# Gate and up weights loaded with rows of 3072 bytes, and a shorter run of warm-up products in front of the attention

## The chip, the cores and the metric

The kernel runs on one core of a Trainium2 chip. The time is device microseconds from start to end of one execution; the median of three executions counts. The core's engines work side by side and wait for each other through semaphores: PE (matrix products; PEld is its weight load), DVE (vectors), ACT (activations), POOL (here mostly indirect transfers) and SP (issues transfers only). Transfers run on 16 DMA engines that all queues share: q1 is SP's queue, q10 is ACT's, q0 is POOL's.

## The reference

One macaron block on x of 2048 tokens (4 x 512) by 512 channels, all in float32. The two feed-forwards have the same weights:

```python
x = x + 0.5 * ffn(layernorm(x))
x = x + attention(layernorm(x))      # 16 heads, rotary, its own layernorm, plus its input
x = x + 0.5 * ffn(layernorm(x))

def ffn(x):                          # 64 experts, 6 of them per token, 192 hidden channels each
    topk_w, topk_ids = grouped_topk(sigmoid(x @ gate_w), bias)
    h = silu(buf @ w_gate) * (buf @ w_up)      # buf: an expert's tokens; w_gate, w_up: 64 x 512 x 192
    y = combine(topk_w, h @ w_down)            # w_down: 64 x 192 x 512
    return y + (silu(x @ ws_gate) * (x @ ws_up)) @ ws_down
```

## The kernel before

The program has three stages: feed-forward 1 (0 to about 404 us in the trace), attention (to about 935 us), feed-forward 2 (to the end). In each feed-forward the router chooses the tokens, and an expert takes at most 96 of them (CAP). The experts are worked on in 32 pairs (q = 0 to 31); a pair is one stage of the loop in `pe_experts`.

For a pair, POOL gathers the tokens' rows from DRAM (`gather`, L1347, 96 rows of 2304 bytes for each expert). PE transposes them (L369), ACT copies them to bufT, and PE multiplies them with the gate and up weights (`pe_gate_up`, L386, 96 products). ACT and DVE make h, PE multiplies with the down weights (`pe_down`, L402, 12 products), DVE scales the result with the routing weight into osb (L1113). POOL then adds osb to the tokens' rows in DRAM by an accumulating indirect transfer (`scatter`, L1371, 96 rows of 2048 bytes). Even experts add into one array (ya_d, in feed-forward 2 the output) and odd ones into another (yb_d, yc_d). A scatter waits until the one before it into the same array has landed (`scattered`). There are eight osb tiles, so the down products can run four pairs ahead of the scatters.

POOL's order is written out in `pool_experts`: in each step two gathers, for a pair three steps ahead, then the even and the odd scatter of a pair two steps back. Each instruction of POOL waits in that order. After the scatter of pair 26 no gather is left.

The weights of a pair lie in one of eight places of a ring (NR = 8): tile gu, 128 partitions by [4, 4, 192] floats (four kinds, expert by gate or up; four blocks c of 128 channels; 192), and tile wd, 128 by [3, 512]. A partition holds four neighbouring rows of a weight matrix, so its part of gate or up of one expert is 4 x 192 floats = 3072 neighbouring bytes in DRAM and in gu. `load_up` (L1455) moves them in four transfers of 384 KB: first the blocks c = 0, 1 of gate and of up, then c = 2, 3, so a row of a transfer has 1536 bytes. `load_down` moves wd in three transfers of 256 KB with rows of 2048 bytes. Each transfer adds 16 to the semaphore of the ring place; `loaded(f, x, n)` is the value after n transfers per filling, and PE waits for it.

SP issues in the order of `sp` and `sp_experts`: seven or eight places are filled before the experts begin, and then the loads of pair q wait until pair q - 8 has been multiplied. After the last load of feed-forward 1, SP fetches attention weights (wqr, L1512); DVE prepares them (L966) between its work for pairs 30 and 31.

After the last product of feed-forward 1, PE multiplies constants (`pe_busy`, L572, 128 x 272 products, their result is not used), waits for the last scatters, and goes on with six more in `pe_attention`; then it transposes the first normalized tiles ZH (`pe_atile`, L431). DVE and ACT meanwhile load x from ya_d and yb_d, take its statistics (L1126 to L1141, L764 to L766) and make ZH (L1148); after the transposes ACT makes xF (L775), DVE xT (L1156), and PE projects (L462).

Of the kernel before, what the change touches and what calls it, by code (L numbers as in the profile page):

```python
# [32 lines left out]
NR, NB, NO = 8, 6, 8  # L33
# [26 lines left out]
def loaded(f, x, n):  # L60

    q, r = x // 2, x // 2 % NR
    times = (E // 2 - 1 - r) // NR + 1
    return 16 * n * (times * f.n + q // NR + 1)
# [8 lines left out]
def macaron_kernel(nc, X_in, ln_w, ln_b, W_in, W_out, gate_w, bias, w_gate, w_up, w_down,  # L73
# [4 lines left out]
    with ExitStack() as ctx:  # L78
# [7 lines left out]
        def sem(name):  # L86
            return ctx.enter_context(nc.semaphore(name))
# [11 lines left out]
        def bank(i):  # L99
            return ps[i // 2][:, i % 2, :]  # L100
# [66 lines left out]
        s_gu = [sem(f"s_gu{r}") for r in range(NR)]  # L167
# [85 lines left out]
        def scattered(e, f, x):  # L253

            e.wait_ge(s_out[x % 2], 16 * (E // 2 * f.n + x // 2 + 1))
# [15 lines left out]
        def pe_tile(e, f, i):  # L271
            e.wait_ge(f_xn, 16 * f.n + i + 1)
            if f.n == 0 and i == 0:
                e.wait_ge(s_c, 32)
            bk = turn(e, (f.n, "xT", i), f_xT, 16 * f.n + i + 1)
            for c in range(4):
                t = e.transpose(bk[:, 128 * c:128 * c + 128], f.xn[i % len(f.xn)][:, 128 * c:128 * c + 128], ident)
            t.then_inc(f_tr, 1)

        def pe_logits(e, f, i):  # L280
            e.wait_ge(f_xT, 16 * f.n + i + 1)
            if i == 0:
                e.wait_ge(s_gw, 16 * (f.n + 1))
            for c in range(4):
                t = e.matmul(bank(4 + i // 8)[:, 64 * (i % 8):64 * (i % 8) + 64],  # L285
                             f.xnT[:, c, 128 * i:128 * i + 128], f.gw[:, c, :], start=(c == 0), stop=(c == 3))
            if i == NT - 1:
                t.then_inc(f_lg, 1)

        def pe_shared_up(e, f, gq, parts=(0, 1, 2)):  # L290
            gate, up, x = f.wsgu[:, 0, :, :], f.wsgu[:, 1, :, :], f.xnT[:, :, S * gq:S * gq + S]
            bg, br, bu = f.ups[gq]
            if bg == 4:

                e.wait_ge(f_sc, f.n + 1)
            elif gq:
                e.wait_ge(f_hs, 4 * f.n + f.ups[:gq].count(f.ups[gq]) + (gq == 3))
            e.wait_ge(s_fw, 80 * (f.n + 1))
            e.wait_ge(f_xT, 16 * f.n + 4 * gq + 4)
            if 0 in parts:  # L300
                for c in range(4):
                    t = e.matmul(bank(bg), gate[:, c, 0:128], x[:, c, :], start=(c == 0), stop=(c == 3))
            if 1 in parts:
                for c in range(4):
                    for w, o in ((gate, 0), (up, 64)):
                        t = e.matmul(bank(br)[o:o + 64, :], w[:, c, 128:F], x[:, c, :], start=(c == 0), stop=(c == 3),
                                     tile_position=(0, o), skip_group_check=True)
            if 2 in parts:
                for c in range(4):
                    t = e.matmul(bank(bu), up[:, c, 0:128], x[:, c, :], start=(c == 0), stop=(c == 3))  # L310
                t.then_inc(f_up, 1)
# [33 lines left out]
        def pe_route(e, f):  # L345
            pe_shared_up(e, f, 0, (1, 2) if f.n else (2,))
            pe_shared_up(e, f, 1)
            pe_shared_up(e, f, 2, (0,) if f.n else (0, 1))
            pe_keys(e, f)
            pe_shared_up(e, f, 2, (1, 2) if f.n else (2,))  # L350
            pe_shared_down(e, f, 0)
            pe_shared_down(e, f, 1)
            pe_shared_up(e, f, 3)
            pe_shared_down(e, f, 2)
            if f.n:
                pe_first(e, f)
            pe_shared_down(e, f, 3, (0,))
            if not f.n:
                pe_first(e, f)
            pe_shared_down(e, f, 3, (1,))  # L360
# [12 lines left out]
        def pe_gate_up(e, f, q):  # L373
            gu = f.ring[q % NR][0]
            e.wait_ge(f_bTs, 64 * f.n + 2 * q + 2)
            e.wait_ge(s_gu[q % NR], loaded(f, 2 * q, 4))
            if q >= 2:
                e.wait_ge(f_h, 32 * f.n + q - 1)
            else:
                e.wait_ge(f_hs, 4 * f.n + 4)  # L380
            for m in range(2):
                bk = ps[1 + q % 2 * 2][:, m, :]
                for j in range(3):
                    for c in range(4):
                        for k in range(2):
                            t = e.matmul(bk[64 * k:64 * k + 64, CAP * j:CAP * j + CAP], gu[:, 2 * k + m, c, j:F:3],  # L386
                                         f.bufT[(2 * q + k) % 4][:, c, :], start=(c == 0), stop=(c == 3),
                                         tile_position=(0, 64 * k), skip_group_check=True)
                t.then_inc(f_gu, 1)
# [23 lines left out]
        def pe_experts(e, f):  # L413
            pe_ready(e, f)
            for st in range(E // 2 + 2):
                if st < E // 2:
                    for x in (2 * st, 2 * st + 1):
                        pe_turned(e, f, x)
                if 0 <= st - 1 < E // 2:
                    pe_gate_up(e, f, st - 1)  # L420
                if st >= 2:
                    pe_down(e, f, st - 2)
# [142 lines left out]
        def pe_fill(e):  # L565
            filled.append(1)
            bk = turn(e, ("fill", len(filled)), a_fill, len(filled))
            e.matmul(bk[:, 0:C_N], ident, cst[:, :], start=True, stop=True).then_inc(a_fill, 1)

        def pe_busy(e, n):  # L570
            for _ in range(n):
                e.matmul(bank(2)[:, 0:C_N], ident, cst[:, :], start=True, stop=True)  # L572
# [67 lines left out]
        def pe_warm(e, n):  # L640
            for _ in range(n):
                e.matmul(bank(7), X[:, 0, 0:128], X[:, 0, :], start=True, stop=True)

        def pe(e):
            e.wait_ge(s_x[0], 16)
            pe_warm(e, 6)
            for g in range(4):
                for i in range(4 * g, 4 * g + 4):
                    pe_tile(e, f1, i)
                    if i:  # L650
                        pe_logits(e, f1, i - 1)
                if g == 0:
                    pe_shared_up(e, f1, 0, (0, 1))
            pe_logits(e, f1, NT - 1)
            pe_route(e, f1)
            pe_experts(e, f1)
            e.wait_ge(f_h, E // 2)
            pe_busy(e, 45)
            for r in range(2):
                scattered(e, f1, E - 2 + r)  # L660
            turned.clear()
            pe_attention(e)
            pe_tile(e, f2, 12)
            pe_tile(e, f2, 13)
            pe_logits(e, f2, 12)
            pe_tile(e, f2, 14)
            pe_logits(e, f2, 13)
            pe_fill(e)
            pe_fill(e)
            pe_logits(e, f2, 14)  # L670
            pe_tile(e, f2, 15)
            pe_logits(e, f2, 15)
            pe_route(e, f2)
            pe_experts(e, f2)
# [775 lines left out]
        def load(e, f, q):  # L1450

            load_up(e, f, q)
            load_down(e, f, q)

        def load_up(e, f, q):  # L1455
            gu = f.ring[q % NR][0]
            x = slice(2 * q, 2 * q + 2)
            for c in (slice(0, 2), slice(2, 4)):
                for m, w in enumerate((w_gate, w_up)):
                    e.dma_start(gu[:, m::2, c, :], w[x].rearrange("x (p c) f -> p x c f", c=4)[:, :, c, :]).then_inc(s_gu[q % NR], 16)  # L1460

        def load_down(e, f, q):
            wd = f.ring[q % NR][1]
# [133 lines left out]

        block = ctx.enter_context(nc.Block())
        block.tensor(pe)
        block.sync(sp)  # L1600
        block.scalar(act)
# [23 lines left out]
```

## Time and profile before

| | us |
|---|---|
| median of 3 runs (1312.18 to 1315.88) | 1313.1 |
| the profiled execution, own time | 1316.83 |
| its span, first to last instruction | 1315.0 |
| PE busy | 1199.3 (91%) |
| POOL busy | 526.3 (40%) |
| queue q1, share of the 16 DMA engines over the span | 51.2% |
| queue q0, share | 19.3% |
| mean granted clock of PE | 0.964 |

Times in the trace count from the first instruction. A share of the DMA engines can exceed 1 a little, since an engine's records overlap. The page counts 180972 packets; a packet is here one row of a transfer or one semaphore update of 4 bytes ("under 512 B"). In a timeline row the bracket at the end gives how long the engine stood idle before and what ended that.

### The profile page before, as it was taken

How to read it: one execution, taken by the hardware profiler on the slowest of the kernel's cores; microseconds unless marked ns; L12 is line 12 of the kernel's file. 1: busy time of each engine (PE TensorE's matmuls, PEld its weight loads, DVE VectorE, ACT ScalarE, POOL GpSimd, SP SyncE). 2: the span in 40 equal slices, each digit the busy share in tenths (PEclk: the TensorE clock that was granted, in tenths of full speed). 3: DMA queues.
4: the chain of work that ended last, by engine and by line, in shares of the span. 5: the costliest groups of instructions: out<-in, count | busy, mean ns of one | idle time of the engine just before them, and what ended most of it. 6: DMA issues, size and time to landing. Idle time of an engine off the chain costs nothing.

```text
span 1315.0 us, 26511 instructions
## 1 busy us (share of the span) xinstructions
PE 1199.3 (91%) x10352; PEld 789.8 (60%) x10352; DVE 614.9 (47%) x1198; ACT 508.3 (39%) x1303; POOL 526.3 (40%) x417
## 2 busy tenths in 40 slices
PE   7998999999779889999999999999999999998770
PEld 5535777776557655665565565564437777776650
DVE  7791222222125677777777866643790222221120
ACT  2222111111113467888788778761122111111100
POOL 0113655555531654443434433100104555655533
PEclk9998999999999889999999999999999999999895
DMA  9989999999988533233423342230959999999977
GB/s 335 396 277 295 322 322 319 315 308 322 308 230 243 159 87 76 66 81 81 125 70 81 107 103 66 81 141 37 370 190 341 320 322 321 315 311 311 314 179 134
DMA packets 180972, 288.73 MB, mean 220 GB/s; under 512 B 21488, under 2 KB 103792, under 8 KB 180848
## 3 DMA queue, kind: packets, MB, share of 16 engines
q1 hardware_dynamic: 144928, 214.73, 51.2%
q0 software_dynamic: 23808, 57.69, 19.3%
q10 hardware_dynamic: 12112, 14.61, 3.2%
q8 instruction: 83, 1.36, 0.4%
q14 instruction: 41, 0.34, 0.1%
HBM read 210.15 MB, written 55.57 MB: 202 GB/s over the span
## 4 chain that ended last, share of the span: by engine, by line
PE 61%; DVE 13%; DMA 12%; issue 5%; ACT 4%; POOL 2%; SPq 1%; ACTq 0%; DVEq 0%; POOLq 0%
PE ps L386 15%; PE ps L402 9%; PE ps L462 5%; PE ps L504 4%; PE ps L516 4%; PE ps L482 4%; DMA out<-osb,tok 4%; DMA ya_d<-osb,tok 3%; DMA buf<-xn_d,tok 3%; PE ps L530 3%; PE ps L369 2%; PE ps L444 2%; PE ps L285 2%; PE ps L572 2%; DVE Mx L1200 2%
## 5 line engine op out<-in xcount | busy, mean ns | idle before, releaser
L386 PE MATMUL ps<-bufT,gu 128*64 128x96 f32 x6144 | 296.6, 258 | 20.0 <-issue 17.4
L386 PEld LDWEIGHTS ps<-bufT,gu 128*64 128x64 f32 x6144 | 286.6, 175 | 29.1 <-issue 18.3
L1200 DVE TENSOR_REDUCE Mx<-ps 128x1 f32<-128x512 f32 x256 | 170.8, 684 | 70.9 <-PE ps L482 64.6
L791 ACT ACTIVATE ps<-ps,Mx 128x512 f32<-128x512 f32 x256 | 175.4, 687 | 49.3 <-DVE Mx L1200 42.9
L402 PE MATMUL ps<-wd,h 64*96 64x512 f32 x768 | 182.5, 608 | 8.6 <-DVE osb L1113 8.3
L747 ACT COPY bufT<-ps 128x384 f32<-128x384 f32 x128 | 60.5, 477 | 312.7 <-PE ps L369 312.5
L806 ACT ACTIVATE PT<-ps 128x512 f32<-128x512 f32 x256 | 159.2, 623 | 50.7 <-PE ps L504 48.4
L1103 DVE TENSOR_TENSOR h<-sg,ps 128x288 f32<-128x288 f32 x64 | 29.1, 454 | 312.1 <-PE ps L386 312.1
L1347 POOL DMA_INDIRECT buf<-xn_d,tok x128 | 130.0, 1015 | 100.4 <-issue 57.5
L1113 DVE TENSOR_SCALAR osb<-ps,gt 96x512 f32<-96x512 f32 x128 | 89.9, 742 | 144.5 <-PE ps L402 144.5
L482 PE MATMUL ps<-St 96*128 96x512 f32 x252 | 117.3, 484 | 7.7 <-ACT ps L791 7.7
L402 PEld LDWEIGHTS ps<-wd,h 64*96 64x96 f32 x768 | 59.6, 161 | 84.3 <-issue 78.5
L504 PE MATMUL ps<-St 98*128 98x512 f32 x256 | 108.7, 425 | 1.5 <-ACT PT L806 1.5
L462 PE MATMUL ps<-xT,wqk 128*128 128x512 f32 x336 | 94.2, 403 | 3.1 <-DVE V L1165 3.1
L1184 POOL TENSOR_TENSOR t<-t,rp 128x512 f32<-128x512 f32 x30 | 38.6, 1285 | 115.7 <-DVE t L1172 115.6
L1371 POOL DMA_INDIRECT out<-osb,tok x32 | 46.7, 1460 | 92.5 <-DMA out<-osb,tok 59.5
L1371 POOL DMA_INDIRECT ya_d<-osb,tok x32 | 46.6, 1458 | 89.5 <-DMA ya_d<-osb,tok 62.2
L369 PEld LDWEIGHTS ps<-cst,buf 96*128 96x128 f32 x512 | 45.5, 142 | 59.7 <-issue 38.9
L1354 POOL TENSOR_SCALAR R<-PM 128x1024 f32<-128x1024 f32 x2 | 7.6, 3810 | 179.2 <-DVE PM L1056 179.2
L756 ACT ACTIVATE sg<-ps 128x288 f32<-128x288 f32 x64 | 26.3, 411 | 135.6 <-PE ps L386 135.6
L482 PEld LDWEIGHTS ps<-St 96*128 96x128 f32 x252 | 48.6, 193 | 48.5 <-ACT ps L791 26.1
L462 PEld LDWEIGHTS ps<-xT,wqk 128*128 128x128 f32 x336 | 65.1, 194 | 18.2 <-issue 3.4
(162 smaller groups left out, 1685.2 us busy)
## 6 DMA issues: line engine op xcount, KB each, us to landing
gu<-in_L_ffn_w_gate SPq DMA_DIRECT2D x128, 384.0 KB, 10.2
gu<-in_L_ffn_w_up SPq DMA_DIRECT2D x128, 384.0 KB, 12.0
wd<-in_L_ffn_w_down SPq DMA_DIRECT2D x192, 256.0 KB, 10.5
St<-HL SPq DMA_DIRECT2D x186, 128.0 KB, 2.4
qkr<-in_L_attn_W_in SPq DMA_DIRECT2D x28, 256.0 KB, 3.4
X<-in_L_attn_X SPq DMA_DIRECT2D x4, 1024.0 KB, 11.2
ya_d<-X SPq DMA_DIRECT2D x4, 1024.0 KB, 18.2
yb_d<-XN ACTq DMA_DIRECT2D x16, 256.0 KB, 2.6
```

Source lines behind the costliest of these rows:

```text
L369: t = e.transpose(bank(x % 2)[:, CAP * c:CAP * c + CAP], f.buf[x % NB][:, 128 * c:128 * c + 128], cst[0:CAP, C_ID:C_ID + CAP])
L386: t = e.matmul(bk[64 * k:64 * k + 64, CAP * j:CAP * j + CAP], gu[:, 2 * k + m, c, j:F:3], f.bufT[(2 * q + k) % 4][:, c, :], start=(c == 0) ...
L402: t = e.matmul(bank(4 + k)[0:CAP, :], f.h[q % 2][p, CAP * j:CAP * j + CAP], wd[p, j, :], start=(j == 0), stop=(j == 2), tile_position=(64 ...
L462: t = e.matmul(bk, w[:, x, c, k, :], xT[y][:, c, :], start=(n == 0), stop=(n == 11))
L482: e.matmul(bank((4, 5, 7)[n % 3]), d[0:96, 0, hl, 128 * qt:128 * qt + 128], d[0:96, 1, hl, :], start=True, stop=True).then_inc(a_sc, 1)
L504: e.matmul(bank(2 + j % 2), d[0:98, 1, hl, 128 * kt:128 * kt + 128], d[0:98, 0, hl, :], start=True, stop=True).then_inc(a_ST, 1)
L791: e.activation(bk, bk, ACT.Exp, bias=Mx[:, qt, hl:hl + 1], accum_out=Dn[:, qt, hl:hl + 1]).then_inc(a_den, 1)
L806: e.activation(PT[n % NP][:, :], bank(2 + j % 2), ACT.Exp).then_inc(a_exp, 1)
L1113: e.tensor_scalar(f.osb[x % NO][:, :], bank(4 + x % 2)[0:CAP, :], f.gt[:, x % 8:x % 8 + 1], None, ALU.mult).then_inc(f_ev, 1)
L1200: e.tensor_reduce(Mx[:, qt, hl:hl + 1], bank((4, 5, 7)[n % 3]), AX, ALU.max, negate=True).then_inc(a_max, 1)
L1347: e.indirect_dma_start(out=f.buf[x % NB][:, :], out_offset=None, in_=f.xn_d, in_offset=bass.IndirectOffsetOnAxis(ap=f.tok[:, x:x + 1], axi ...
L1371: e.indirect_dma_start(out=f.y[x % 2], out_offset=bass.IndirectOffsetOnAxis(ap=f.tok[:, x:x + 1], axis=0), in_=f.osb[x % NO][:, :], in_off ...
```

## The change

`load_up` moves gate and up of a pair in two transfers of 768 KB with rows of 3072 bytes, in place of four of 384 KB with rows of 1536 bytes. PE's wait counts two transfers per filling in place of four. The down weights stay in three transfers. The run of constant products after feed-forward 1 has 34 products in place of 45.

```diff
         def pe_gate_up(e, f, q):
             gu = f.ring[q % NR][0]
             e.wait_ge(f_bTs, 64 * f.n + 2 * q + 2)
-            e.wait_ge(s_gu[q % NR], loaded(f, 2 * q, 4))
+            e.wait_ge(s_gu[q % NR], loaded(f, 2 * q, 2))
...
             e.wait_ge(f_h, E // 2)
-            pe_busy(e, 45)
+            pe_busy(e, 34)
...
         def load_up(e, f, q):
             gu = f.ring[q % NR][0]
             x = slice(2 * q, 2 * q + 2)
-            for c in (slice(0, 2), slice(2, 4)):
-                for m, w in enumerate((w_gate, w_up)):
-                    e.dma_start(gu[:, m::2, c, :], w[x].rearrange("x (p c) f -> p x c f", c=4)[:, :, c, :]).then_inc(s_gu[q % NR], 16)
+            for m, w in enumerate((w_gate, w_up)):
+                e.dma_start(gu[:, m::2, :, :], w[x].rearrange("x (p c) f -> p x c f", c=4)).then_inc(s_gu[q % NR], 16)
```

On SP, the first loads of feed-forward 1 before (gu_108 and wd_109 are the ring place of pair 0, gu_110 that of pair 1; 128x2x384 is 128 partitions, two experts, 384 floats):

```order
L1460 DMA gu_108<-in_L_ffn_w_gate 128x2x384
L1460 DMA gu_108<-in_L_ffn_w_up 128x2x384
L1460 DMA gu_108<-in_L_ffn_w_gate 128x2x384
L1460 DMA gu_108<-in_L_ffn_w_up 128x2x384
L1466 DMA wd_109<-in_L_ffn_w_down 128x512 x3
L1460 DMA gu_110<-in_L_ffn_w_gate 128x2x384
L1460 DMA gu_110<-in_L_ffn_w_up 128x2x384
```

The same place now; the line numbers are one lower:

```order
L1459 DMA gu_108<-in_L_ffn_w_gate 128x2x768
L1459 DMA gu_108<-in_L_ffn_w_up 128x2x768
L1465 DMA wd_109<-in_L_ffn_w_down 128x512 x3
L1459 DMA gu_110<-in_L_ffn_w_gate 128x2x768
L1459 DMA gu_110<-in_L_ffn_w_up 128x2x768
```

Two issues stand for four, with the same bytes; the order of pairs and of the other transfers on SP is the same.

On PE, between feed-forward 1 and the attention (wd_123 is the last down weights, ZH_84 the first normalized tile), - is before and + is now:

```order
 L402 MATMUL ps<-wd_121,h_142 96x512 x6
 L402 MATMUL ps<-wd_123,h_143 96x512 x6
-L572 MATMUL ps<-cst_50 128x272 x51
+L572 MATMUL ps<-cst_50 128x272 x40
 L431 MATMUL ps<-cst_50,ZH_84 128x128 x4
 L572 MATMUL ps<-cst_50 128x272 x2
```

The 45 and the 6 of the attention stood as 51 in a row, now there are 40; nothing else on PE moves.

## Rows read from the trace of the kernel before

**Rows 1.** Stretches: length, PE, PEld, DVE, ACT, POOL busy (x), clock, DMA share, GB/s

```profile
119.00:231.00 112.00, 112.00 (x1682) 85.23 (x1679) 24.62 (x40) 20.66 (x71) 59.61 (x50) 1.00 1.07 323
290.00:371.00 81.00, 70.25 (x968) 52.64 (x969) 16.18 (x26) 13.09 (x44) 43.05 (x35) 0.96 1.08 318
```

**Rows 2.** Chain that ended last: start us, us, what

```profile
218.80 4.43 PE ps L386 x96
...
226.79 4.43 PE ps L386 x96
...
235.73 7.70 DMA ya_d<-osb,tok
244.29 7.61 DMA ya_d<-osb,tok
...
379.86 6.08 DMA wqr<-in_L_attn_W_in
...
396.15 23.57 PE ps L572 x102
...
1280.19 4.13 DMA yc_d<-osb,tok
```

**Rows 3.** Timeline, POOL: start us, us, engine, line, operation, names [idle before]

```profile
131.77 1.51 POOL L1371 DMA_INDIRECT ya_d<-osb,tok  x1 [5.43 <-DVE osb L1113]
...
136.66 1.01 POOL L1347 DMA_INDIRECT buf<-xn_d,tok  x1 [0.30 <-issue]
...
397.70 1.42 POOL L1371 DMA_INDIRECT ya_d<-osb,tok  x1 [3.35 <-DVE osb L1113]
...
1014.72 1.50 POOL L1371 DMA_INDIRECT out<-osb,tok  x1 [5.45 <-DVE osb L1113]
```

**Rows 4.** Timeline of the attention's head

```profile
414.11 1.00 DVE L1148 TENSOR_SCALAR ZH<-X,MV,RS 128x512 f32<-128x512 f32 x2
...
417.20 0.21 ACT L766 ACTIVATE sm<-sm 128x4 f32<-128x4 f32 x1
...
418.52 0.15 DVE L1141 SCALAR_TENSOR_TENSOR sm<-MV,RS 128x2 f32<-128x2 f32 x1
...
419.56 0.63 PE L431 MATMUL ps<-cst,ZH 128*128 128x128 f32 x4
...
420.23 2.90 ACT L775 ACTIVATE xF<-ps,lnb,lnw 128x128 f32<-128x128 f32 x8 [2.83 <-PE ps L431]
...
423.44 0.75 PE L431 MATMUL ps<-cst,ZH 128*128 128x128 f32 x4 [1.40 <-DVE ZH L1148]
```

**Rows 5.** Stretch of PE's last down products in feed-forward 1, columns as in rows 1

```profile
389.00:395.00 6.00, 3.77 (x10) 1.65 (x12) 2.08 (x4) 0.00 (x0) 2.84 (x2) 0.50 0.34 38
```

**Rows 6.** DMA in 950 to 952 us: gate and up rows of 1536 bytes alone

```profile
DMA packets 509, 0.74 MB, mean 368 GB/s; under 512 B 30, under 2 KB 509, under 8 KB 509
```

**Rows 7.** DMA in 924 to 926 us: the same rows

```profile
DMA packets 528, 0.76 MB, mean 381 GB/s; under 512 B 32, under 2 KB 528, under 8 KB 528
```

**Rows 8.** DMA in 10.5 to 12 us: mostly shared weights, rows of 3072 bytes

```profile
DMA packets 231, 0.62 MB, mean 414 GB/s; under 512 B 23, under 2 KB 23, under 8 KB 231
```

**Rows 9.** DMA in 870 to 872 us: shared weights of feed-forward 2, rows of 3072 bytes

```profile
DMA packets 225, 0.63 MB, mean 314 GB/s; under 512 B 20, under 2 KB 21, under 8 KB 225
```

**Rows 10.** DMA queues in 108 to 371 us: packets, MB, share of 16 engines

```profile
q1 hardware_dynamic: 37254, 57.88, 67.0%
q0 software_dynamic: 10203, 24.78, 39.2%
```

**Rows 11.** Timeline, SP: the last weight loads of either feed-forward

```profile
366.00 6.34 SPq L1466 DMA_DIRECT2D wd<-in_L_ffn_w_down  x6
...
1252.54 4.00 SPq L1466 DMA_DIRECT2D wd<-in_L_ffn_w_down  x6
```

**Rows 12.** DMA in 1016.2 to 1019.7 us, after the scatter issued at 1014.72

```profile
DMA packets 891, 1.30 MB, mean 371 GB/s; under 512 B 55, under 2 KB 890, under 8 KB 890
```

**Rows 13.** DMA in 1033.4 to 1036.9 us, after the scatter issued at 1031.96

```profile
DMA packets 764, 1.26 MB, mean 359 GB/s; under 512 B 78, under 2 KB 419, under 8 KB 763
```

## The prediction

> **What bounds the kernel now.** I read the table of stretches first. From 119 to 231 us PE is busy for 112.00 of 112 us, and from 290 to 371 for 70.25 of 81, while the DMA engines are full in both (1.07, 1.08) [rows 1]. The reader is to see that the transfers don't keep up: the ring, filled ahead, hides it at first, and late in the stage PE waits. The chain of waits comes second. From pair to pair it hangs on the scatter into ya_d, which holds the chain 7.70 and 7.61 us, with a start 8.56 us after the last one [rows 2]. In POOL's timeline the first scatter starts at 131.77; the one at 244.29 is the 13th after it, so a loop takes 112.52/13 = 8.66 us [rows 2, 3]. The scatter at 235.73 landed at 243.43 and the next began 0.86 us later [rows 2]. So two things bound a feed-forward: the bytes that the full DMA engines still have to move, and this loop, whose 7.6 us are mostly waiting in the same engines. Last comes the end of feed-forward 1: the attention weights wqr land at 385.94, and PE's constant products hold the chain for 23.57 us from 396.15 [rows 2].
>
> **Part 1, the warm-up products.** 51 products took 23.57 us [rows 2], 0.462 each; 11 fewer are 5.1 us. PE would reach the first transposes at 414.5 in place of 419.56, and ZH is there from about 414.6, half of its row of two [rows 4]. But ACT does the second statistics (to 417.41) ahead of xF in its order, and DVE ends its statistics at 418.67. So xF starts at 417.4 in place of 420.23, and all behind it moves by **2.8 us**, which I take. It can't be more than 5.1. It can be nothing: PE then stands idle from about 417.3 (two transposes, three products) to the third transposes, at 423.44 - 2.8 = 420.6, and PE behind a stall can run slowly: from 389 to 395, after a wait, its clock was 0.50 [rows 4, 5].
>
> **Part 2, the transfers.** Bytes, ring and order on SP stay; 128 issues of 768 KB stand for 256 of 384 KB, and PE's wait names the same bytes. SP is off the chain, so fewer issues count nothing. What changes is the row. Rows of 1536 bytes alone moved at 368 and 381 GB/s with the queue full [rows 6, 7]; rows of 3072 bytes at 414 [rows 8], and once at 314, just after an empty queue [rows 9]. Of a feed-forward's 32 pairs 24 are loaded while the experts run: 24 x 4 x 384 KB = 37.7 MB. That takes 102.6 or 99.1 us at the old rates and 91.2 at 414: a saving of 7.9 to 11.4 us; at 314 it would cost 17. The rows with a full queue are nearest, so I take 9.
>
> A rule of the Trainium skill would give less: in "DMA: Bandwidth & Descriptors", section "Why small descriptors are slow (HBM only)", each packet costs about three cycles beside one per 32 bytes, and joining pieces is worth it only up to 256 bytes. By it 51 cycles for 1536 bytes would become 49.5, 3%, about 3 us in place of 9 (an estimate from that page), and the sum below would end near 1302. The trace doesn't agree: the rates of rows 6 to 8 differ by 9 to 13%.
>
> The 9 us are not the gain yet. From 108 to 371 us the scatters and gathers of q0 took 39.2 of 106.2 parts of the engines' time, 0.37 [rows 10]. They keep their pace by the loop, so what q1 saves brings the end of the loads forward by 9/0.63 = 14.2 us: from 372.3 to 358.1 in feed-forward 1, from 1256.5 to 1242.3 in feed-forward 2 [rows 11]. Fewer scatters are done by then, and the rest runs with empty engines.
>
> **Part 3, the loop.** A scatter has 96 rows, six for each engine. If one row of q1 goes between two of them, and it grows from a mean of 1676 bytes (1024 of 1536, 384 of 2048) to 2633, each costs 957/25.9 = 37 ns more (414/16 = 25.9 GB/s an engine): 0.2 us, a loop of 8.85. With empty engines a scatter lands 4.13 us after its start [rows 2]; with the 0.86 that is a loop of 5.0, and I take 5.5, since wqr still moves. With two gathers in it POOL alone needs 131.77 to 137.67 and a gap, 6.2 [rows 3].
> - Feed-forward 1: at 358.1, (358.1 - 131.8)/8.85 = 25.6 loops are done. The scatter of pair 31 is 5.4 further, one at 6.2 and 4.4 at 5.5: 30.4 us, start at 388.5 in place of 397.70 [rows 3]: **9 us**. PE doesn't hold it up: what kept its last products is wqr, behind the loads on SP, and it moves with them.
> - Feed-forward 2: (1242.3 - 1014.7)/8.85 = 25.7 loops [rows 3], 5.3 left: 29.9 us, start at 1272.2, and of the odd one 1.8 later, 1274.0 in place of 1280.19 [rows 2]: **6 us**.
> - Bounds: without the 0.2 and with loops of 5.0 the two are 14 and 10 us. Below nothing they go if the loop grows (rivals).
>
> Loads ahead of the experts get shorter too; routing covers that, as PE starts on pair 0 from its gather.
>
> **Sum.** 2.8 + 9 + 6 = 17.8 us off the profiled execution's own 1316.8 is 1299. The median of the runs is 3.7 lower, so 1295.3; I say **1295**.
>
> **Rivals.**
> - A, the rows don't pay (20%). The engines are held by memory, not by rows: rows 9 show 3072-byte rows at 314 GB/s. Against it stand rows 8. Then the head alone is left: 1313.1 - 2.8 = 1310; with half of the rate's gain 1303.
> - B, the scatters wait longer (16%). The scatter issued at 1014.72 ended its issue at 1016.22, and in the 3.5 us after it 890 of 891 packets had under 2 KB [rows 12]: none of its rows, which have 2048 bytes, had moved. It stands behind what q1 has queued. If what stands ahead is a number of rows, the wait grows with the mean row, 3.5 x 957/1676 = 2.0 us, and the loop becomes 10.8. Loads: 263 us held 28 loops, so q0 needs 263 x 0.37/28 = 3.5 us a loop, and q1 263 x 0.63 - 9 = 157 us. T - 108 = 157 + 3.5 (T - 131.8)/10.8 gives T = 329, 18.3 pairs scattered; PE is at most four pairs ahead, and its 8.7 remaining stages take 8.0 us each (226.79 - 218.80 in rows 2), so its last down products end near 402 and the scatter starts near 404: 6 us late, and as much in feed-forward 2. 1313 + 12 - 3 = 1322. It decides from a loop of about 10 us on; below that the earlier end of the loads pays for it. Against it: in rows 12 (891 - 55)/16 = 52 rows for each engine passed in that time, nearly all of 1536 bytes, and beside the scatter of 1031.96, with mixed rows, (764 - 78)/16 = 43 in the same 3.5 us [rows 13]. The wait seems to be one of time, not of rows. The Trainium skill names the mechanism in "DMA: Bandwidth & Descriptors", section "Queues, rings and completion order": an engine takes queues in turn, a whole packet at a time, so a larger packet means a longer turn; by that rule B is the outcome. No run here shows its size.
> - C, both feed-forwards at the upper bound (8%): 1313 - 14 - 10 - 3 = 1286; the loop loses its wait as the ring refills sooner.
>
> **How the numbers follow.** The forecast has 56%, with a range of its own from 1286 to 1305 (the head at 0 or 5, the rate at 368 or 381, loops of 5.0 or 6.2). The range of 1284 to 1315 takes in C and A and leaves out most of B. A change under 0.3% (3.9 us) can't be told from none here. Faster: forecast 56, C 8, a fifth of A 4: 0.68. Same: the rest of A: 0.16. Slower: B, 0.16.
>
> **What would show it.** In the new profile: q1 above 390 GB/s where gate and up load alone; the last weight load issued near 358 and 1242; starts of the scatters into ya_d 8.6 to 8.9 us apart while loads run and 5 to 6 behind them; the last even one's start near 388 and 1272; 40 constant products in 18.5 us, and xF beginning 21 us after PE's last down products in place of 24. Wrong would be loops of 10 us or more (B), the same end of the loads (A), or a clock of 0.50 at the first transposes, which takes the head's term away.

## The result and the profile after

| | before | after |
|---|---|---|
| median of 20 runs each, us | 1315.45 | 1309.68 |
| ratio of after to before, 95% interval | | 0.9962 (0.9951 to 0.9974) |
| profiled execution, us (span) | 1316.83 (1315.0) | 1314.33 (1312.4) |

The change brought 5.0 us by the ratio of the means (5.8 between the medians), where 18 were forecast. The profiled execution of after was the slowest of its 20, so the stages are compared, not the ends. A feed-forward is measured here from the start of its first scatter to the start of its last even one; the attention lies between the two.

| stage, us | before | after | difference |
|---|---|---|---|
| start of the first scatter | 131.77 | 132.56 | +0.8 |
| feed-forward 1 | 265.93 | 263.09 | -2.8 |
| head, last even scatter to the first rotation (DVE L1172) | 33.86 | 31.74 | -2.1 |
| the rest of the attention | 583.16 | 586.10 | +2.9 |
| feed-forward 2 | 263.65 | 261.93 | -1.7 |
| behind it, to the end of the span | 36.63 | 36.99 | +0.4 |

The stretches of after, which answer to [rows 1] (length, PE, PEld, DVE, ACT, POOL busy, clock, DMA share, GB/s):

```profile
119.00:231.00 112.00, 112.00 (x1672) 85.23 (x1672) 24.62 (x40) 20.65 (x71) 58.21 (x48) 1.00 1.06 325
290.00:371.00 81.00, 72.81 (x1022) 52.51 (x1020) 16.73 (x27) 13.80 (x45) 42.51 (x34) 1.00 1.06 325
```

The reader is to see that the full engines move 325 GB/s in place of 323 and 318, not 9% more. SP's timeline answers to [rows 11]:

```profile
350.35 12.16 SPq L1465 DMA_DIRECT2D wd<-in_L_ffn_w_down  x6
362.55 11.98 SPq L1511 DMA_DIRECT2D wqr<-in_L_attn_W_in  x4
...
1236.46 11.61 SPq L1465 DMA_DIRECT2D wd<-in_L_ffn_w_down  x6
```

The last weight loads are issued at 362.51 and 1248.07, 9.8 and 8.5 us earlier than before. So the loads did come forward. An issue is not a landing: in the DMA records the last row of these weights ends at 375.8 and 1258.7, 13.3 and 10.6 us behind the issue; in the kernel before it was 382.6 and 1267.7, 10.3 and 11.2 behind. The chain of waits, which answers to [rows 2], shows what took their place:

```profile
238.64 7.68 DMA ya_d<-osb,tok
247.18 8.12 DMA ya_d<-osb,tok
256.17 8.10 DMA ya_d<-osb,tok
265.13 8.22 DMA ya_d<-osb,tok
274.21 8.49 DMA ya_d<-osb,tok
283.56 8.41 DMA ya_d<-osb,tok
```

A scatter holds the chain for 7.7 to 8.5 us, where it was 7.70 and 7.61. POOL's timeline answers to [rows 3]; these are the even scatters:

```profile
132.56 1.51 POOL L1371 DMA_INDIRECT ya_d<-osb,tok  x1 [5.42 <-DVE osb L1113]
...
238.64 1.46 POOL L1371 DMA_INDIRECT ya_d<-osb,tok  x1 [2.59 <-DMA ya_d<-osb,tok]
...
355.24 1.47 POOL L1371 DMA_INDIRECT ya_d<-osb,tok  x1 [0.30 <-issue]
364.39 1.47 POOL L1371 DMA_INDIRECT ya_d<-osb,tok  x1 [1.65 <-DMA ya_d<-osb,tok]
373.27 1.43 POOL L1371 DMA_INDIRECT ya_d<-osb,tok  x1 [5.21 <-DMA ya_d<-osb,tok]
380.45 1.42 POOL L1371 DMA_INDIRECT ya_d<-osb,tok  x1 [4.02 <-DMA ya_d<-osb,tok]
385.44 1.42 POOL L1371 DMA_INDIRECT ya_d<-osb,tok  x1 [1.58 <-DVE osb L1113]
390.71 1.42 POOL L1371 DMA_INDIRECT ya_d<-osb,tok  x1 [1.80 <-DVE osb L1113]
395.65 1.42 POOL L1371 DMA_INDIRECT ya_d<-osb,tok  x1 [1.76 <-DMA ya_d<-osb,tok]
```

The first twelve loops take (238.64 - 132.56)/12 = 8.84 us each; before, it was (235.73 - 131.77)/12 = 8.66 [rows 2, 3]. The reader is to see also that the loop stays at 8.9 us (364.39 to 373.27) behind the last issue at 362.51, and that loops of 4.9 to 5.3 us begin only at 380.45. In the kernel before, these are the three even scatters ahead of the last one, and what ACT waited for beside them:

```profile
372.64 1.42 POOL L1371 DMA_INDIRECT ya_d<-osb,tok  x1 [5.08 <-DMA ya_d<-osb,tok]
381.00 1.42 POOL L1371 DMA_INDIRECT ya_d<-osb,tok  x1 [5.22 <-DMA ya_d<-osb,tok]
391.20 1.42 POOL L1371 DMA_INDIRECT ya_d<-osb,tok  x1 [7.06 <-DVE osb L1113]
```

```profile
385.96 1.99 ACT L718 CAST wq<-wqr 128x1024 fp32r<-128x1024 f32 x2 [13.58 <-DMA wqr<-in_L_attn_W_in]
```

There the two loops behind the last issue at 372.34 took 8.4 and 10.2 us, and the last scatter starts at 397.70 [rows 3]. The 8.4 ends with a wait for the scatter before it; the 10.2 ends with a wait for PE's results, which are late because ACT stood waiting for wqr (experiments e8 and e9).

PE and the attention's head (answers to [rows 4]): PE's last down products, the constant products, the first transposes, then ACT's first xF, and the stretch around the transposes, columns as in rows 1.

```profile
386.01 2.82 PE L402 MATMUL ps<-wd,h 64*96 64x512 f32 x12 [1.58 <-DVE osb L1113]
388.76 18.60 PE L572 MATMUL ps<-cst 128*128 128x272 f32 x80
413.08 1.13 PE L431 MATMUL ps<-cst,ZH 128*128 128x128 f32 x4 [5.71 <-DVE ZH L1148]
...
415.68 1.49 ACT L775 ACTIVATE xF<-ps,lnb,lnw 128x128 f32<-128x128 f32 x4
```

```profile
410.00:417.00 7.00, 3.92 (x13) 3.35 (x14) 5.94 (x24) 1.86 (x8) 0.00 (x0) 0.51 1.02 375
```

PE's last down products end at 388.8. Before, they began only at 391.23 and ran slowly, at the clock of 0.50 [rows 5]:

```profile
391.23 4.92 PE L402 MATMUL ps<-wd,h 64*96 64x512 f32 x12 [6.75 <-DVE osb L1113]
```

So the 40 products are done at 407.4; PE stands idle for 5.7 us, and the transposes run at a granted clock of 0.51, near the 1.2 GHz level. xF still begins at 415.7, 20.0 us behind the last even scatter, where it was 22.5.

### The profile page after: what moved, and what is told of

It reads as the page before. It is cut to its first block, busy times and chain, and to the rows that moved or that the text cites. A ratio compares the mean times of both kernels' runs of the same rounds, so it can differ in the third digit from the quotient of the medians.

```text
span 1312.4 us, 26339 instructions
## 1 busy us (share of the span) xinstructions
PE 1195.3 (91%) x10330; PEld 783.4 (60%) x10330; DVE 615.0 (47%) x1198; ACT 509.7 (39%) x1303; POOL 526.9 (40%) x417
## 4 chain that ended last, share of the span: by engine, by line
PE 49%; DMA 25%; DVE 13%; issue 5%; POOL 3%; ACT 3%; ACTq 0%; POOLq 0%; SPq 0%; DVEq 0%
PE ps L386 9%; DMA ya_d<-osb,tok 8%; DMA out<-osb,tok 8%; PE ps L402 5%; PE ps L462 5%; PE ps L504 4%; PE ps L516 4%; PE ps L482 4%; DMA buf<-xn_d,tok 4%; DMA yc_d<-osb,tok 3%; PE ps L530 3%; PE ps L444 3%; PE ps L285 2%; PE ps L369 2%; DVE Mx L1200 2%
## 5 line engine op out<-in xcount | busy, mean ns | idle before, releaser
L386 PE MATMUL ps<-bufT,gu 128*64 128x96 f32 x6144 | 290.4, 255 | 0.0
L386 PEld LDWEIGHTS ps<-bufT,gu 128*64 128x64 f32 x6144 | 279.9, 173 | 8.8 <-issue 1.8
L369 PE MATMUL ps<-cst,buf 96*128 96x96 f32 x512 | 62.8, 258 | 26.2 <-DMA buf<-xn_d,tok 24.8
L462 PEld LDWEIGHTS ps<-xT,wqk 128*128 128x128 f32 x336 | 65.0, 194 | 18.6 <-issue 3.8
```

The source lines that it names most:

```text
L369: t = e.transpose(bank(x % 2)[:, CAP * c:CAP * c + CAP], f.buf[x % NB][:, 128 * c:128 * c + 128], cst[0:CAP, C_ID:C_ID + CAP])
L462: t = e.matmul(bk, w[:, x, c, k, :], xT[y][:, c, :], start=(n == 0), stop=(n == 11))
```

## The experiments

All ratios are to the kernel before, run on the same chip in the same set. The table is worked out from the profiles: loop is the mean of the first twelve of feed-forward 1, then the last weight load of feed-forward 1 (end of its issue), then the lengths of the feed-forwards.

| run | rows, bytes | ratio (95% interval) | loop | last load | ff 1 | ff 2 |
|---|---|---|---|---|---|---|
| before | 1536 | | 8.66 | 372.3 | 265.9 | 263.6 |
| after | 3072 | 0.9962 (0.9951 to 0.9974) | 8.84 | 362.5 | 263.1 | 261.9 |
| e1, 45 products | 3072 | 0.9971 (0.9950 to 0.9993) | 8.85 | 364.2 | 263.1 | 261.5 |
| e2, 34 products | 1536 | 0.9984 (0.9960 to 1.0008) | 8.69 | 372.4 | 266.2 | 259.4 |
| e3, four arrays | 1536 | 0.9990 (0.9969 to 1.0012) | 7.98 | 372.9 | 263.6 | 261.9 |
| e4, four arrays | 3072 | 1.0006 (0.9981 to 1.0030) | 7.98 | 370.0 | 263.6 | 259.4 |
| e5, after again | 3072 | 0.9976 (0.9962 to 0.9989) | 8.87 | 363.6 | 261.5 | 261.9 |
| e6, down 6144 | 3072 | 1.0147 (1.0131 to 1.0162) | 9.47 | 345.3 | 272.3 | 270.9 |
| e7 | 768 | 1.0208 (1.0185 to 1.0230) | 8.64 | 387.2 | 280.1 | 275.0 |
| e8, casts later | 1536 | 0.9959 (0.9937 to 0.9981) | 8.69 | 371.2 | 259.4 | 258.3 |
| e9, casts later | 3072 | 0.9982 (0.9961 to 1.0003) | 8.86 | 364.8 | 263.2 | 261.9 |
| e10, four arrays, down 6144 | 3072 | 0.9999 (0.9981 to 1.0017) | 7.98 | 366.2 | 263.4 | 259.9 |
| e11, as e8 | 1536 | 0.9940 (0.9916 to 0.9964) | 8.67 | 372.0 | 258.7 | 259.1 |
| e12, casts later | 3072 and 1536 | 0.9956 (0.9938 to 0.9974) | 8.72 | 368.4 | 260.5 | 260.8 |

**Each half of the change alone (e1, e2).**

```diff
 # e1, on the changed kernel
-            pe_busy(e, 34)
+            pe_busy(e, 45)
 # e2, on the kernel before
-            pe_busy(e, 45)
+            pe_busy(e, 34)
```

> The new transfers with 45 products. Theory L (the loop): the transfers ended 11 to 12 us earlier, but up to that point the scatter loop sets the pace, and it grew from 8.6 to 8.9 us, so a feed-forward got only 2 to 3 us shorter; and 34 products are too few now that PE is done at 388.8 in place of 396.1: in the changed kernel PE stood idle from 407.4 to 413.1, the clock fell to 0.50 in it, and the attention gave back 2.9 us. By L this run is faster than the changed kernel: 6 to 8 us under the kernel before (ratio 0.994 to 0.9955), transposes from about 413 at full clock. Rival H (the 34 products are what gained): 0 to 3 us under the kernel before (0.998 to 1.000).

> The old transfers with 34 products. Theory L: PE's last down products are late here (391), so the products still reach the transposes; 2 to 3 us under the kernel before (0.998), and the feed-forwards as before (last even scatters near 397.7 and, from the start of the stage, as before). Rival H: 4 to 5 us under it (0.9965). A third possibility, that the clock falls here too: 0 to 2 us over it.

e1 gained 3.8 us, between what H (0 to 3) and L (6 to 8) gave it; e2 gained 2.1 us, as L said, but its interval takes in no change. The head is as long with 45 products (31.98 us) as with 34 (31.74), since PE's last down products end 6 to 7 us earlier with the new rows. With the old rows 34 products bring the head from 33.86 to 31.39 us. So in the head the two halves cover the same 2 us and don't add; whether they add in the whole time (3.8 and 2.1 beside 5.0) is within the noise. The rest of the attention takes 579 to 585 us in the profiles of e1, e2, e5, e8, e9, e11 and e12, and 586.1 in after. That the idle PE cost after 2.9 us there, as L had it, is not shown: e1, without that idle time, is no faster than after, and e9, with a clock of 0.59 at the transposes (412 to 420 us), took 582.7. The longest two are after and e5 (584.7), the same kernel, so a smaller loss isn't ruled out.

**The scatters freed of their loop (e3, e4).** The edit on either row length, with the waits for the last scatters widened to four:

```diff
-        s_out = [sem(f"s_out{r}") for r in range(2)]
+        s_out = [sem(f"s_out{r}") for r in range(4)]
-        f1 = Ffn(0, (ya_d, yb_d), ...
+        f1 = Ffn(0, (ya_d, yb_d, z0_d, z1_d), ...
-            e.wait_ge(s_out[x % 2], 16 * (E // 2 * f.n + x // 2 + 1))
+            e.wait_ge(s_out[x % 4], 16 * (E // 4 * f.n + x // 4 + 1))
...
-            if x >= 2:
-                scattered(e, f, x - 2)
+            if x >= 4:
+                scattered(e, f, x - 4)
```

> Old transfers, 45 products, and each scatter goes to one of four arrays in turn, so that it waits for the scatter four before it and not two before; two of the arrays are never summed, so half of the experts' output is left out. Theory L: here the weights bind late in the stage (PE waits for them from pair 25 on), so the freed loop brings little: 8 us under the kernel before (0 to 14). Rival E (full DMA engines bind, whatever the loop): within 4 us of the kernel before.

> New transfers, 45 products, and four arrays in turn as in the run before (half of the experts' output is left out). Theory L: the loop no longer holds the scatters back, so the earlier end of the loads shows in full: last even scatter near 380 and 1262 in place of 395.7 and 1275.4, 20 to 36 us under the kernel before, and 12 to 25 us under the run with four arrays and the old transfers. Rival E: within 4 us of the new transfers with two arrays, and the two row lengths differ by no more than they do with two arrays (3 to 8 us).

e3 suits both theories; e4 tells them apart. Theory L, that the loop alone binds, missed by over 20 us: e4 ends where the kernel before does. The loop shrank to PE's pace, 7.98 us, but now the weights come late. PE's gate and up products of pairs 27 and 28, and the even scatters beside them, in e4:

```profile
344.65 6.38 PE L386 MATMUL ps<-bufT,gu 128*64 128x96 f32 x96 [4.99 <-issue]
354.71 4.50 PE L386 MATMUL ps<-bufT,gu 128*64 128x96 f32 x96
```

```profile
340.42 1.47 POOL L1371 DMA_INDIRECT z_d<-osb,tok  x1 [3.64 <-DVE osb L1113]
...
355.37 1.47 POOL L1371 DMA_INDIRECT ya_d<-osb,tok  x1 [9.09 <-DVE osb L1113]
```

The last gate or up weights of pair 27 landed at 344.56, 0.09 us before PE began. POOL now waits 9.09 us for PE, and no longer for the arrays. The engines are shared: what the scatters get sooner, the weights get later. So far theory E stands, and with four arrays both row lengths end feed-forward 1 after 263.6 us (both with the stall on wqr that e8 takes out).

**More and fewer bytes in a row (e5, e6, e7).** e5 is the changed kernel unchanged.

```diff
 # e6, on the changed kernel (PE's wait counts one transfer)
-            for j in range(3):
-                e.dma_start(wd[:, j, :], w_down[x].rearrange("x (p j) h -> (x p) j h", j=3)[:, j, :])...
+            e.dma_start(wd[:, :, :], w_down[x].rearrange("x (p j) h -> (x p) j h", j=3))...
 # e7, on the changed kernel (PE's wait counts eight)
+            for c in range(4):
-            for m, w in enumerate((w_gate, w_up)):
-                e.dma_start(gu[:, m::2, :, :], w[x].rearrange("x (p c) f -> p x c f", c=4))...
+                for m, w in enumerate((w_gate, w_up)):
+                    e.dma_start(gu[:, m::2, c, :], w[x].rearrange("x (p c) f -> p x c f", c=4)[:, :, c, :])...
```

> The changed kernel itself, to stand beside the two row lengths of this set on the same chip: 4 to 6 us under the kernel before (ratio 0.9955 to 0.997).

> The changed kernel with the down weights in one transfer with rows of 6144 bytes in place of three with 2048. Theory E (the DMA engines' time is shared out between weights and scatters, and the rows pay little there): another third of the rows of q1 goes, the weights take a larger share, the loads end earlier again (355 or before, 359 in the changed kernel), the scatter loop grows (9.0 to 9.3 us, 8.9 there), and the feed-forwards change by less than 1.5 us each: ratio to the kernel before 0.993 to 0.997. Theory P (each row costs its 9 ns, as in an idle engine, in the mix too): 16 rows less for each engine and pair, 0.14 us, 24 pairs: 3.5 us for each feed-forward, ratio 0.990 to 0.9915. Theory L (only the loop counts): slower by 2 to 5 us than the changed kernel, as the loop grows.

> The changed kernel with gate and up in eight transfers with rows of 768 bytes: 96 rows more for each engine and pair than with 3072. Theory E: the weights' share falls, the scatter loop gets shorter (8.2 to 8.5 us), the loads end later (385 or behind), PE waits for weights; total rate of the mix 1 to 3% under the old kernel's 315 GB/s; 3 to 12 us over the kernel before (ratio 1.002 to 1.009). Theory P: 96 x 9 ns = 0.86 us a pair, 20 us for each feed-forward, of which 7 us stood already in the kernel before: some 26 us over the kernel before, ratio 1.02. Theory L: the shorter loop wins: at or under the changed kernel (0.994 to 0.997).

The DMA view of 145 to 285 us, where all engines are full, one kernel after the other: e7 (768 bytes), after (3072), e6 (3072 and 6144); the columns are those of rows 6 and 10.

```profile
DMA packets 36536, 41.79 MB, mean 299 GB/s; under 512 B 3122, under 2 KB 27207, under 8 KB 36516
...
q0 software_dynamic: 5799, 13.68, 41.9%
```

```profile
DMA packets 18564, 44.88 MB, mean 321 GB/s; under 512 B 2071, under 2 KB 2071, under 8 KB 18543
...
q0 software_dynamic: 5613, 13.34, 40.3%
```

```profile
DMA packets 14880, 45.65 MB, mean 326 GB/s; under 512 B 1609, under 2 KB 1609, under 8 KB 14860
...
q0 software_dynamic: 5163, 12.15, 37.6%
```

The same view of the kernel before:

```profile
DMA packets 25418, 44.38 MB, mean 317 GB/s; under 512 B 2475, under 2 KB 15741, under 8 KB 25399
...
q0 software_dynamic: 5718, 13.55, 40.4%
```

So the total grows with the row (299, 317, 321, 326), but from 1536 to 3072 bytes only by 1.3% (less still beside e8 and e11, which reach 319 with rows of 1536); and with every step q0 moves less (13.68, 13.55, 13.34, 12.15), as q1 takes part of its time. In e6 that ends badly. Its even scatters early and late, and the stretch between (columns as in rows 1):

```profile
237.55 1.46 POOL L1371 DMA_INDIRECT ya_d<-osb,tok  x1 [0.30 <-issue]
247.47 1.46 POOL L1371 DMA_INDIRECT ya_d<-osb,tok  x1 [0.30 <-issue]
...
386.11 1.43 POOL L1371 DMA_INDIRECT ya_d<-osb,tok  x1 [5.51 <-DMA ya_d<-osb,tok]
391.03 1.42 POOL L1371 DMA_INDIRECT ya_d<-osb,tok  x1 [1.77 <-DMA ya_d<-osb,tok]
396.05 1.42 POOL L1371 DMA_INDIRECT ya_d<-osb,tok  x1 [1.18 <-DMA ya_d<-osb,tok]
401.13 1.42 POOL L1371 DMA_INDIRECT ya_d<-osb,tok  x1 [0.30 <-issue]
406.21 1.42 POOL L1371 DMA_INDIRECT ya_d<-osb,tok  x1 [0.36 <-issue]
```

```profile
360.00:375.00 15.00, 14.68 (x205) 10.47 (x201) 2.31 (x4) 1.92 (x6) 9.14 (x8) 0.97 0.71 171
```

The weights are issued 17 us earlier than in the changed kernel, the engines fall to a share of 0.71 (SP has nothing to send until 375.09, when it may fetch wqr), and seven pairs still have to be scattered one after the other. PE is behind too, since in POOL's order the gathers stand behind the scatters: it is busy for 14.68 of these 15 us, and its last down products begin at 399.75. The engines moved 1.6% more a second than in the changed kernel, and the run is 1.5% slower than the kernel before. Theories E and P had the wrong sign; L had the sign and a quarter of the size. e7 is the other side: the shortest loop with two arrays (8.64), but PE waits for weights from pair 21 on. There theory P's number fits, 1.02 forecast and 1.0208 measured, as if each row cost its price where the weights are late; E had the direction and under half of the size. So none of E, P and L holds alone: the sharing decides which of two chains is late, the one of the weights and wqr (768, and the kernel before) or the scatters' (3072 and, far more, 6144).

**Where feed-forward 1 got its 2.8 us (e8, e9), and the long rows freed of the loop (e10).**

```diff
 # e8 on the kernel before, e9 on the changed one
-                    if q == E // 2 - 2 and not f.n:
+                    if q == E // 2 - 1 and not f.n:
                         act_first_weights(e)
...
-                if q == E // 2 - 2 and not f.n:
+                if q == E // 2 and not f.n:
                     dve_first_weights(e)
...
+            e.wait_ge(w_hi, 2)
             sp_attention(e)
```

The last line makes SP issue the attention's own loads only after ACT's casts. e10 is e4 with 34 products and with the down weights as in e6.

> The kernel before (old transfers, 45 products) with the two casts of wq moved behind the last pair on ACT and on DVE, so that no expert waits for wqr. Theory W (what feed-forward 1 got from the rows is mostly that wqr landed earlier: in the kernel before ACT waits for it to 385.96 and DVE to 387.04, and PE's last down products stand at 391.23, in the changed kernel at 386.01): feed-forward 1, from the first scatter to the last even one, 260 to 262 us in place of 265.9, as with the new rows; 4 to 6 us under the kernel before (ratio 0.9955 to 0.997). Theory R (the rows' gain is the rate of the DMA engines): feed-forward 1 at 264 to 266, within 2 us of the kernel before.

> The changed kernel with the same move of the casts. Theory W: the scatters' chain ends feed-forward 1 there, not wqr, so nothing moves: feed-forward 1 at 261.5 to 263, ratio to the kernel before as the changed kernel's, 0.996 to 0.9975. Theory R, with rows and casts each bringing its own: 0.993 to 0.995.

> Rows of 3072 and 6144 bytes with the scatters over four arrays in turn (half of the experts' output is left out); 34 products. With two arrays these rows were 19 us over the kernel before: loops of 9.4 us, then 6 to 7 pairs still to scatter behind the last weight row. Theory L+E (that loss is the scatter loop alone; freed of it, the same DMA work ends as with the other rows): feed-forwards of 259 to 264 us, ratio to the kernel before 0.995 to 1.001. Rival (long rows slow the engines themselves): still 1.010 or more.

Theory W held. e8's ratio lies in its band and feed-forward 1 is 0.6 us shorter than forecast; e9's ratio lies 0.0007 over its band and feed-forward 1 0.2 us. PE's last down products in e8, and its even scatters:

```profile
385.30 2.82 PE L402 MATMUL ps<-wd,h 64*96 64x512 f32 x12 [1.58 <-DVE osb L1113]
```

```profile
373.68 1.42 POOL L1371 DMA_INDIRECT ya_d<-osb,tok  x1 [5.11 <-DMA ya_d<-osb,tok]
381.64 1.42 POOL L1371 DMA_INDIRECT ya_d<-osb,tok  x1 [4.81 <-DMA ya_d<-osb,tok]
386.63 1.42 POOL L1371 DMA_INDIRECT ya_d<-osb,tok  x1 [1.85 <-DMA ya_d<-osb,tok]
391.68 1.42 POOL L1371 DMA_INDIRECT ya_d<-osb,tok  x1 [0.89 <-DMA ya_d<-osb,tok]
```

In the kernel before, ACT waited for wqr until 385.96 and DVE did its part until 389.40, with the h and osb of the last pair behind it; PE's last products began at 391.23. The changed kernel escapes that because wqr comes 5.7 us earlier, as ACT's cast shows:

```profile
380.26 1.99 ACT L718 CAST wq<-wqr 128x1024 fp32r<-128x1024 f32 x2 [7.42 <-DMA wqr<-in_L_attn_W_in]
```

With the casts out of the way, the old rows end feed-forward 1 after 259.4 us, 4 us sooner than the new ones (263.2 in e9), whose time the move doesn't change. In the run times the two stand in the same order (0.9959 and 0.9982), with intervals that overlap. And e10 takes back all that e6 lost in feed-forward 1 (263.4 us in place of 272.3): it was the loop, not the long rows themselves.

**The old rows with the casts later, once more, and rows of both lengths (e11, e12).** e11 is e8 once more; e12 is e8 with this:

```diff
-            for c in (slice(0, 2), slice(2, 4)):
-                for m, w in enumerate((w_gate, w_up)):
-                    e.dma_start(gu[:, m::2, c, :], w[x].rearrange("x (p c) f -> p x c f", c=4)[:, :, c, :])...
+            e.dma_start(gu[:, 0::2, :, :], w_gate[x].rearrange("x (p c) f -> p x c f", c=4))...
+            for c in (slice(0, 2), slice(2, 4)):
+                e.dma_start(gu[:, 1::2, c, :], w_up[x].rearrange("x (p c) f -> p x c f", c=4)[:, :, c, :])...
```

> The kernel before with the two casts of wq behind the last pair, once more, to tell whether it stands under the changed kernel too. Theory W: 0.994 to 0.997 of the kernel before, feed-forward 1 at 259 to 261 us; rival: its first time was a lucky one, 0.997 to 1.000.

> As that run, with gate in one transfer with rows of 3072 bytes and up in two with rows of 1536. By the trade between loads and loop: loop between 8.6 and 8.9 us, last load issued between 371 and 363, feed-forwards between those of the old and the new rows, 259 to 263 us, ratio 0.994 to 0.998. By theory R (the rows' rate counts): under the run with the old rows by 3 us or more, 0.992 to 0.9935.

e11 has the lowest median of all, 1305.24 us, 0.9940 of the kernel before; e8, the same kernel, 0.9959. The changed kernel had 0.9962 and 0.9976, in other sets, so e11 and e8 stand under it in both pairs, with intervals that overlap. e12 lies between in loop and loads, and is no better than e8; theory R, which wanted 3 us less than e8, fails. No gain from longer rows shows there.

## Why the prediction was wrong

- **Part 1, the head: the number right, the reason only in part.** 40 products took 18.6 us (18.5 forecast), and xF begins 20.0 us behind the last even scatter in place of 22.5: 2.5 us, 2.8 forecast. With the old rows 34 products do bring that (e2). With the new rows 45 products have the same short head (e1), since PE is early; so in the changed kernel the term was covered twice. That PE is early also made 27 us of the forecast 21 from its last down products to xF. A clock near 0.50 at the transposes was there and did not undo the term.
- **Part 2, the rate: mis-sized.** "9 us" saved by the rate stood on rows of a lone queue. Alone, the new rows do move faster (944 to 946 us of after, loads alone):

```profile
DMA packets 419, 0.79 MB, mean 396 GB/s; under 512 B 46, under 2 KB 46, under 8 KB 419
```

  396 against 368 and 381 [rows 6, 7] is 4 to 8%, not 9 to 13; 414 [rows 8] was the start of the kernel. Beside scatters and gathers the total rose from 317 to 321, 1.3%: over the 250 us between the first scatter and the drained queue that is 3.2 us, in place of 9. The estimate from the Trainium skill ("DMA: Bandwidth & Descriptors", section "Why small descriptors are slow (HBM only)"), 3 us and an end near 1302, came nearer, though alone the rows pay more than its 3%, and 1302 is still 8 us too early. The 14.2 us by which the last issue should come earlier were 9.8 and 8.5, those by which the last weights landed earlier 6.8 and 9.1, and a part of these was taken from q0.
- **Part 3, the end of the loop: the step that failed.** The loop itself was near: 8.84 us in the first twelve, 8.92 on average to 373.27 (8.85 forecast). What failed is "With empty engines ... I take 5.5", counted from the last issue on. The engines are not empty then: the last weights land 13.3 us behind that issue and wqr behind them, and the loops there took 8.9 and 7.2 us before those of 5. With the issue and the loop as measured, the rule gives 362.5 + 6.2 + 4.0 x 5.5 = 390.7 for feed-forward 1; the scatter started at 395.65. So of the 7.1 us by which it missed 388.5, the tail is 5.0 and the later issue most of the rest. In feed-forward 2 the rule gives 1273.6 with its own loop of 8.86 us, and 1275.41 was measured.
- **The second failure: what the 388.5 was set against.** The forecast took a model of after from a measurement of before. Put on the kernel before, the same rule gives 372.3 + 6.2 + 2.2 x 5.5 = 390.6 and 1256.5 + 6.2 + 2.1 x 5.5 = 1274.3 (3.2 and 3.1 loops left), 7 and 4 us under what stood in its trace. Some 11 of the forecast gain are that difference. In feed-forward 1 it is the stall on wqr: in e8 and e11, where no expert waits for wqr, the rule gives 391.2 and 392.0, and the traces have 391.68 and 392.39. The prediction names the stall ("what kept its last products is wqr") but gives it no time of its own. So the rule holds for rows of 1536 bytes there, and is 2.6 to 5.0 us short for rows of 3072 in feed-forward 1 (after, e1, e5, e9). Rule against rule, 390.6 to 388.5 and 1274.3 to 1272.2, the gain is 2.1 us for each feed-forward; that 2.8 and 1.7 were measured is luck, as the next two points show.
- **What feed-forward 1 gained** is the end of that stall, by e8 and e9, and not the rate. With it gone, rows of 1536 bytes have the shorter feed-forward 1 (259.4 and 258.7 against 263.2).
- **Feed-forward 2** has no wqr. Its 1.7 us are within what profiles of one program differ: with the old rows they show 263.6, 259.4, 258.3 and 259.1, with the new ones 261.5 to 261.9. The 263.6 is that of the kernel before, where the gate and up weights of pair 29 came late (PE idle for 3.85 us before 1247.22); the other three are shorter than all with the new rows. Whether the rows lose there stays open; that they don't gain 6 is shown.
- **Rivals.** A ("the rows don't pay") has nearly the right size, 1310 against 1309.7, by luck and not by its reason: the loads did end earlier. B ("the scatters wait longer") has the right mechanism at a smaller size: it put 2.0 us on a scatter's wait for its first row, and in the DMA records (even scatters from 145 to 330 us) that row moves on average 4.6 us behind the scatter's start with rows of 1536 bytes and 5.1 with 3072 (4.1 with 768, 5.4 with 3072 and 6144); the loop grew by 0.2. With 6144 bytes B is the outcome, and its turning point was put too high: a loop of 9.47 already costs 6 us more than before in feed-forward 1, where 10 was named. The rule of the Trainium skill behind B ("DMA: Bandwidth & Descriptors", section "Queues, rings and completion order": an engine takes the queues in turn, a whole packet of descriptors at a time) fits the loops of 8.64, 8.66, 8.84 and 9.47 us for ever longer rows. C's bound for feed-forward 2 comes to 11 us by its own terms, not 10; nothing hangs on it.

## What to carry to other kernels

Run the model of a forecast on the kernel before first: where it doesn't give back the measured end, its error goes into the gain. Count what is still on its way behind the last issue. Where two queues share full engines, what a longer row brings one queue is in part taken from the other (0.2 of 0.7 MB from 1536 to 3072 bytes, 1.2 of 2.0 from there to 6144); ask which of the two chains is late at the end, and look at what a late transfer blocks (here one cast in the middle of an engine's order) before making the transfers faster.

## What was not expected of the hardware

- In the DMA records, a plain row most often takes 36 ns (768 bytes), 65 (1536), 84 (2048), 121 (3072) and 234 (6144): a fixed part of about 9 ns beside 18.7 for 512 bytes. By that price the 32 rows fewer for each engine and pair would save 0.29 us in a loop of 8.66, 3.3% (an estimate); between full queues the total rose by 1.3%.
- The most bytes per second (326 GB/s in e6) came with nearly the worst time (1.0147): a mean rate doesn't say which queue gets it.
- A chain of scatters, each waiting for the one before it into its array, ran at 4.9 to 5.3 us with empty engines and on average at 8.6 to 9.5 with full ones. Transfers that end early leave the engines idle in the end (a share of 0.71 in e6) with the chain still to run.
